# Moving the weight-fold evacuations from ScalarE to VectorE, and the layer-norm scalars from VectorE to ScalarE

### Which function is being tuned?

```python
def _layernorm(x, axis=-1, eps=1e-5):
    m = jnp.mean(x, axis=axis, keepdims=True)
    v = jnp.var(x, axis=axis, keepdims=True)
    return (x - m) / jnp.sqrt(v + eps)
...
        B, S, E = (2, 4096, 2048)
        H, D, M = (16, 128, 1024)
...
        normed_q = rms_norm(query_input, norm_query_w)     # query_input = _layernorm(x)
        proj = normed_q @ W_in.T
        q = proj.reshape(B, S, H, D) @ W_q.T
        k = stored_patterns @ W_k.T
        v = stored_patterns @ W_v.T
        b = jax.nn.sigmoid(beta)
        scores = jnp.einsum('bshd,hmd->bhsm', q * b, k)
        probs = jax.nn.softmax(scores, axis=-1)
        attn_out = jnp.einsum('bhsm,hmd->bshd', probs, v)
        retrieved = rms_norm(attn_out.reshape(B, S, H * D), norm_retrieved_w)
        return retrieved + query_input
...
    x = x + attn(_layernorm(x))
    x = x + ffn(_layernorm(x))      # silu(gate) * up, then down, int8 weights
```

### Which lines change?

VectorE instead of ScalarE copies the folded halves out of PSUM. The three 128x1 operations behind the square roots, until now on VectorE between two handovers, run on ScalarE. The order in which the passes emit their parts is otherwise kept.

```diff
@@ emit_fold
                 if h >= 1:
-                    wait(Rt, cS, fold_evac_val[h - 1][hf])
+                    wait(Rt, cV, fold_evac_val[h - 1][hf])
...
-                wait(Rs, cT, t1)
-                t2 = cS.tick()
-                Rs(lambda En, d=dst3, s=src3, hf=hf:
-                   En.activation(d[:, hf * 8:hf * 8 + 8, :],
-                                 s[:, hf * 8:hf * 8 + 8, :], AF.Copy).then_inc(cS.h, 1))
+                wait(Rv, cT, t1)
+                t2 = cV.tick()
+                Rv(lambda En, d=dst3, s=src3, hf=hf:
+                   En.tensor_copy(d[:, hf * 8:hf * 8 + 8, :],
+                                  s[:, hf * 8:hf * 8 + 8, :]).then_inc(cV.h, 1))
@@ B_S2
             Rs(lambda En, W=W: En.sqrt(wrk[:, W + 10:W + 11],
                                        wrk[:, W + 8:W + 9]).then_inc(ss.h, 1))
-            b_sqrt_val[j] = t
-
-        def B_V1b(j):
-            W = 32 + j * 16
-            wait(Rv, ss, b_sqrt_val[j])
-            chain2_val[j] = VC(
-                lambda En, W=W: En.tensor_mul(wrk[:, W + 11:W + 12], wrk[:, W + 10:W + 11],
-                                              wrk[:, W + 13:W + 14]),
-                lambda En, j=j, W=W: En.tensor_mul(bbs[:, j:j + 1], wrk[:, W + 9:W + 10],
-                                                   wrk[:, W + 13:W + 14]),
-                lambda En, j=j, W=W: En.tensor_scalar(a1s[:, j:j + 1], wrk[:, W + 9:W + 10],
-                                                      1.0, None, ALU.add),
-                final=cV)
-
-        def B_S2b(j):
...
-            wait(Rs, cV, chain2_val[j])
+            wait(Rs, ss, t)
+            t = ss.tick()
+            Rs(lambda En, W=W: En.mul(wrk[:, W + 11:W + 12], wrk[:, W + 10:W + 11],
+                                      wrk[:, W + 13:W + 14]).then_inc(ss.h, 1))
+            Rs(lambda En, j=j, W=W: En.mul(bbs[:, j:j + 1], wrk[:, W + 9:W + 10],
+                                           wrk[:, W + 13:W + 14]))
+            Rs(lambda En, j=j, W=W: En.add(a1s[:, j:j + 1], wrk[:, W + 9:W + 10], 1.0))
+            wait(Rs, ss, t)
             if j >= 2:
                 wait(Rs, cT, tr_val[j - 2])
@@ the loop
                 B_S2(k - 1)
-                B_V1b(k - 1)
-                B_S2b(k - 1)
                 B_T1(k - 1)
```

More of the change, by code:

```diff
@@ L374, in B_S2 @@
         def B_S2(j):
+            xt = f32v(O_XT[j % 3], 2048)
+            nqs = bfv(O_NQS[j % 2], 2048)
             W = 32 + j * 16
@@ L380, in B_S2 @@
                                        wrk[:, W + 8:W + 9]).then_inc(ss.h, 1))
-            b_sqrt_val[j] = t
-        def B_V1b(j):
-            W = 32 + j * 16
-            wait(Rv, ss, b_sqrt_val[j])
-            chain2_val[j] = VC(
-                lambda En, W=W: En.tensor_mul(wrk[:, W + 11:W + 12], wrk[:, W + 10:W + 11],
-                                              wrk[:, W + 13:W + 14]),
-                lambda En, j=j, W=W: En.tensor_mul(bbs[:, j:j + 1], wrk[:, W + 9:W + 10],
-                                                   wrk[:, W + 13:W + 14]),
-                lambda En, j=j, W=W: En.tensor_scalar(a1s[:, j:j + 1], wrk[:, W + 9:W + 10],
-                                                      1.0, None, ALU.add),
-                final=cV)
-        def B_S2b(j):
-            xt = f32v(O_XT[j % 3], 2048)
-            nqs = bfv(O_NQS[j % 2], 2048)
-            W = 32 + j * 16
-            wait(Rs, cV, chain2_val[j])
+            wait(Rs, ss, t)
[6 more added lines that the diff above has]
+            wait(Rs, ss, t)
             if j >= 2:
@@ L435, in _build_nc @@
         b_ld_val = [None] * NT
-        b_sqrt_val = [None] * NT
-        chain2_val = [None] * NT
         win_ld[0], win_ld[1] = pre_win_ld
```

### Where does the old version spend its time?

How to read it: one execution, slowest core, us unless ns; L and a number is a source line. 1 busy time by engine, 2 the same in 40 slices (tenths; PEclk the granted TensorE clock), 3 DMA queues, 4 the chain that set the end, 5 groups by cost and what they waited for, 6 DMA issues and landing times.

```text
span 2130.3 us, 20654 instructions; the slowest of 8 cores (2113.3 to 2130.3 us)
## 1 busy us (share of the span) xinstructions
PE 1805.5 (85%) x8488; PEld 839.6 (39%) x8488; DVE 211.2 (10%) x447; ACT 633.5 (30%) x604; POOL 176.6 (8%) x239
## 2 busy tenths in 40 slices
PE   3489678888811799999999999999998969899795
PEld 2434333434301344444444444444443424344342
DVE  3300000000078000000000000000000020100202
ACT  4741365665565111111111111111113212222120
POOL 3200110000012000000000000000000010000101
PEclk8679868888855899999999999999998989989898
DMA  9600320000043222212222221222213131321302
GB/s 286 193 1 1 97 81 0 1 1 1 1 177 138 79 79 80 72 67 79 79 79 79 79 72 67 79 79 80 79 40 109 40 99 40 79 65 36 109 20 60
DMA packets 42370, 154.67 MB, mean 73 GB/s; under 512 B 6181, under 2 KB 6182, under 8 KB 36902
## 3 DMA queue, kind: packets, MB, share of 16 engines
q0 software_dynamic: 23984, 84.00, 11.8%
q1 hardware_dynamic: 18294, 69.35, 10.1%
HBM read 103.10 MB, written 16.78 MB: 56 GB/s over the span
## 4 chain that ended last, share of the span: by engine, by line
PE 79%; ACT 8%; DMA 6%; DVE 4%; issue 3%; POOL 1%; SPq 0%; DVEq 0%; ACTq 0%; POOLq 0%
PE PS L967 21%; PE PS L982 20%; PE PS L1107 19%; PE PS L484 5%; PE PS L578 3%; PE PS L593 2%; DMA out<-arena 2%; DMA arena<-patT 2%; ACT arena L622 2%; PE PS L642 1%; PE PS L615 1%; PE PS L609 1%; ACT arena L332 1%; ACT arena L404 1%; ACT arena L461 1%
## 5 line engine op out<-in xcount | busy, mean ns | idle before, releaser
L1107 PE MATMUL PS<-arena 128*128 128x512 bf16 x1956 | 453.4, 387 | 53.1 <-DVE arena L1046 42.8
L967 PE MATMUL PS<-arena 128*128 128x512 bf16 x2048 | 455.1, 381 | 5.5 <-DMA arena<-wu 5.5
L982 PE MATMUL PS<-arena 128*128 128x512 bf16 x1984 | 438.7, 379 | 0.0
L1107 PEld LDWEIGHTS PS<-arena 128*128 128x128 bf16 x1956 | 193.8, 99 | 297.5 <-issue 75.7
L967 PEld LDWEIGHTS PS<-arena 128*128 128x128 bf16 x2048 | 200.8, 98 | 249.1 <-issue 9.1
L991 ACT ACTIVATE arena<-PS,sgc_s 128x1024 bf16<-128x1024 f32 x64 | 71.3, 1114 | 735.5 <-PE PS L976 735.5
L982 PEld LDWEIGHTS PS<-arena 128*128 128x128 bf16 x1984 | 194.3, 98 | 233.9
L1074 ACT ACTIVATE arena<-arena 128x2048 bf16<-128x2048 int8 x64 | 121.7, 1909 | 351.5 <-PE PS L1096 342.1
L622 ACT ACTIVATE arena<-PS 128x1024 bf16<-128x1024 f32 x128 | 129.3, 1024 | 61.7 <-PE PS L609 61.6
L999 DVE TENSOR_TENSOR arena<-arena 128x1024 bf16<-128x1024 bf16 x64 | 44.3, 693 | 851.3 <-ACT arena L994 851.3
L484 PE MATMUL PS<-arena 128*128 128x512 bf16 x496 | 117.1, 390 | 8.2 <-ACT arena L461 8.2
(11 more groups left out here) (110 smaller groups left out, 935.5 us busy)
## 6 DMA issues: line engine op xcount, KB each, us to landing
arena<-wg POOLq DMA_DIRECT2D x64, 512.0 KB, 3.4
arena<-wu POOLq DMA_DIRECT2D x64, 512.0 KB, 4.2
arena<-win SPq DMA_DIRECT2D x16, 1024.0 KB, 7.5
arena<-x SPq DMA_DIRECT2D x16, 1024.0 KB, 8.1
arena<-wd SPq DMA_DIRECT2D x64, 256.0 KB, 2.6
arena<-patT SPq DMA_DIRECT2D x16, 512.0 KB, 4.3
x1sp<-arena SPq DMA_DIRECT2D x8, 1024.0 KB, 4.2
arena<-x1sp POOLq DMA_DIRECT2D x32, 256.0 KB, 4.9
```

Of the source, the lines that this page charges most:

```text
L967: En.matmul(PG[:, half * 512:half * 512 + 512], wgb[:, hc * 128:(hc + 1) * 128], x1nT3[:, hc, half * 512:half * 512 + 512], start=(hc == 0 ...
L982: En.matmul(PU2[:, half * 512:half * 512 + 512], wub[:, hc * 128:(hc + 1) * 128], x1nT3[:, hc, half * 512:half * 512 + 512], start=(hc == ...
L1107: En.matmul(PS[:, j * 512:(j + 1) * 512], fuse3[:, ic, j * 128:(j + 1) * 128], wdb[:, c * 512:(c + 1) * 512], start=(ic == 0), stop=(ic == ...
```

### How fast was the old version?

| | us |
|---|---|
| time, median of 2 runs | 2124.04 (2121.77 to 2126.31) |
| time of the profiled execution | 2131.86 |
| its span, slowest core (0) | 2130.3 |
| TensorE busy | 1805.5 (85%) |
| ScalarE busy | 633.5 (30%) |
| VectorE busy | 211.2 (10%) |
| GpSimd busy | 176.6 (8%) |

### What was predicted before the run?

ScalarE was taken to bound the old pass; the new one is a closed ring of 15.3 us against about 10.9. 31 us over 7 passes plus 5 to 6 for the first tile: about +37, 2160 us, range 2145 to 2178.

### What happened to the run time?

Run time went up by 1.7%.

| | before | changed |
|---|---|---|
| time, median | 2126.84 us | 2162.28 us |
| ratio to before | | 1.0169 (95% interval 1.0152 to 1.0186) |
| span of the profiled execution | 2130.3 us | 2159.4 us |
| first stage ends, median of the 8 cores | 108.9 us | 141.4 us |

A forecast was written before the change was run, and what follows sets the result against it.

The forecast's parts named there:

- The statistics enter the path, the new pass is a ring of 15.3 us: First-stage loop: evacuations on VectorE precede the tile's statistics, closing the pass into a ring of 15.3 us against about 10.9.
- One f32 evacuation of 1,024 columns on VectorE takes 1.2 us: Fold evacuations: each 1024-element f32 copy put at 1.2 us, from a 2048 bf16 copy of 1.22; four take 4.9 us.
- copies of 0.7 us: Fold evacuations on VectorE: if the f32 copy runs at 0.7 us, the total is nearer +27 us.
- +31 us in 7 passes: First-stage loop: each of 7 passes grows by 4.4 us, 31 us in all.
- The first tile 5 to 6 us later: Start of the loop: the first tile's statistics also come behind four evacuations, 5 to 6 us later.
- The handover to VectorE was about 1 us of the old pass: Old pass: the removed VectorE handover took about 1 us, already counted in the sums.
- No later stage gives it back: After the changed stage: a barrier follows, so no later stage regains the total of about +37 us.
- the forecast +37: Whole kernel: total loss of about +37 us from the longer passes and the later first tile.
- VectorE's copies may be held up by GpSimd's casts, +50 us: Fold evacuations: if GpSimd's casts hold up VectorE's copies, passes grow by up to 2 us each, +50.
- The way to not slower, 2096 us: First-stage loop: statistics in effect overtake evacuations, ScalarE's 4 us relief counts in 7 passes, 2096 us; VectorE's fixed order opposes it.
- The 4 us of ScalarE per pass: First-stage loop: ScalarE bounds the old pass, and the change frees some 4 us of it per pass.

### Why was the prediction right?

The main cause: in VectorE's queue the statistics of a tile came to stand behind the four fold evacuations of the pass. The evacuations wait for folds, the folds stand behind the transposes of the tile before on TensorE, those wait for its scaling, and that for its statistics. Work that had run beside the pass was closed into a ring, and a pass went from 10.7 to 15.0 us (medians of the cores). That this order makes the loss is shown from both sides. With the kernel before left as it was and only a wait added, that VectorE starts the statistics after the pass's evacuations on ScalarE, the time was 1.0157 of before (1.0131 to 1.0183), against 1.0169 for the change. With the change left as it was and only the statistics emitted ahead of the folds, it was 0.9951 of before (0.9936 to 0.9967), with VectorE busy just as long, 62.8 us against 62.5 us. With two of the four evacuations ahead of the statistics and two behind, the pass lay between, at 12.6 us: just the two later evacuations, 2.4 us, had left the ring.

Point by point, as the prediction had it:

- **The statistics enter the path, the new pass is a ring of 15.3 us.** Right. Measured 14.98 us. The terms, predicted and read in one pass of the changed kernel: end of transposes to first evacuation 0.95 and 0.96 us; four evacuations 4.9 and 4.62 us (4.85 in another pass); statistics with their chain 4.2 and 4.1 us; roots and scalars on ScalarE 1.0 and 0.87 us; scaling 2.1 and 2.1 us. The evacuations were counted as 4 full copies in a row, and they nearly are: the copies are back to back in VectorE's queue.
- **One f32 evacuation of 1,024 columns on VectorE takes 1.2 us.** Right, 1.215 us median, all 32 between 1.214 and 1.226 us. The choice was not worked out, though: the row it was taken from, a copy of 2,048 bf16 columns in 1.22 us, goes with 1.2 us if the time follows the bytes and with 0.7 us if it follows the columns. Both values were named, and that the higher one came is in part luck. The Trainium skill, page "VectorE: DVE Perf Modes", section "Why PSUM operands drop a tier", says that with an operand in PSUM the engine runs f32 at its plain rate and other data at twice that at most; the trace agrees, since 1,024 f32 columns cost as much as the 2,048 bf16 columns of the other copy out of PSUM (1.219 us). For copies of 0.7 us the prediction gave +27 us without the working: 0.5 us less in each of four copies and 7 passes is 14 us, and with the first tile about +21. It comes to +27 if the folds, 0.9 us a half on TensorE, then set the pace, which the prediction doesn't say. No run has such copies.
- **+31 us in 7 passes.** On the median core 7 times 4.23 is 29.6 us: 1 to 2 us too much, mostly in the evacuations and the scalars.
- **The first tile 5 to 6 us later.** The direction was right, the size wrong: the first scaling started at 29.6 to 31.7 us on the cores against 27.1 to 27.8 us, 1.9 to 3.9 us later on the same core, median 2.9. The first tile's statistics came 8 us and more later. But the first scaling of the kernel before also stood behind four evacuations, on ScalarE, and the new path adds only the statistics behind them. With the statistics ahead of the folds, the first scaling started at 21.7 to 22.7 us. The two measured terms, 29.6 and 2.9, add up to the 32.5 us of the stage.
- **The handover to VectorE was about 1 us of the old pass.** Somewhat less: with the three one-column operations alone moved to ScalarE, a pass was 0.7 us shorter (medians of the cores).
- **No later stage gives it back.** Right as far as the last barrier: 32.5 us behind the first stage, 33 us there. About 3 us of the total of 35 to 36 us come on top, and no run locates them. That the total came within 1 to 2 us of the forecast +37 is partly luck, for the stage's own loss was put 4 us too high, and these 3 us were in no term.
- **VectorE's copies may be held up by GpSimd's casts, +50 us.** This didn't happen. A cast of 1.89 us ran inside the stretch of four copies (95.40 in 94.71 to 99.33), and no copy took more than 1.226 us.
- **The way to not slower, 2096 us: statistics overtaking the evacuations in effect.** It didn't happen, because the order in the queue holds: idle before the statistics is 0.0 in the changed kernel, so their tile had long landed. The Trainium skill, page "PSUM — Partial Sum Buffer", section "Engine vs sequencer instructions", says that VectorE's and ScalarE's queues are strictly first in, first out; the trace agrees with that number. When the order was changed in the program, the gain came: 2116.91 us, not the 2096 us put beside it, since the loads of `W_in` (7.6 us) and their casts (1.9 us) then bound the pass, at 9.7 us on the median core.

The 4 us of ScalarE per pass, which the prediction's best case counted in full, were never all to be had, for ScalarE did not bound the old pass alone, as the prediction had it. In the pass that it shows, ScalarE was busy 7.9 of 10.97 us and stood idle 3 us, for TensorE (1.30 and 0.34) and VectorE (1.41), and the DMA engines were already 0.91 busy. With the evacuations off ScalarE and the order mended, a pass was 1.1 us shorter than before (medians of the cores), not 4.

Where the expected relief of ScalarE went: ScalarE's busy time in the stage fell from 62 to 38 us, and it stood idle for it, 10.1 us in one pass, waiting for VectorE. Of the two halves of the change, the evacuations alone made it 1.0188 of before (1.0141 to 1.0236), and the scalars alone 0.9985 (0.9962 to 1.0009), with the first stage 6.2 us shorter: the second half is sound in the stage, though its gain in the whole time isn't clear of noise. Beside the evacuations it makes the ring 0.4 us shorter (14.98 against 15.34 us a pass).

### What carries over to other kernels?

Before work is moved to an idle engine, look at what stands behind it in that engine's queue, and whether what it waits for depends on that: VectorE at 36% (33 of 91 us) was slack only because its own work ran a pass ahead. The time of a pass is then the sum of the ring, not the largest busy time, and it can be summed from rows before anything runs. Where such a move is wanted, emit the work that runs ahead first; and check the loads, which were the next bound here after 1.1 us per pass.

### What did the runs show of the hardware?

- Multiplies of two 128x1 columns on VectorE last until the end of a GpSimd cast that started before them, and copies out of PSUM don't. In the kernel before, timeline rows in which the two meet:

```profile
47.41 1.90 POOL L303 CAST arena<-arena 128x2048 bf16<-128x2048 f32 x1 [0.79 <-DMA arena<-win]
47.50 1.81 DVE L389 TENSOR_TENSOR bbs_s<-wrk_s 128x1 f32<-128x1 f32 x1
...
68.56 1.90 POOL L303 CAST arena<-arena 128x2048 bf16<-128x2048 f32 x1 [0.29 <-PE PS L318]
69.83 0.63 DVE L387 TENSOR_TENSOR wrk_s<-wrk_s 128x1 f32<-128x1 f32 x1 [5.29 <-ACT wrk_s L379]
```

  The multiply takes 0.16 us alone, and here 1.81 and 0.63 us, each to the moment at which the cast ends (49.31 and 70.46). The Trainium skill, page "SBUF — State Buffer", section "SBUF: two separate sides", says that a VectorE operation with two inputs in SBUF shares a port pair with GpSimd under an exclusive lock, which whichever starts first holds for its whole instruction; the trace agrees, and the copies with one PSUM input (1.214 to 1.226 us, with or without a cast beside them) are the other side of it. On the profiled core the multiplies took 6.6 us over the 8 tiles, where 16 times 0.16 is 2.6. So these 4 us are probably part of why the scalars gained on ScalarE; no run separates them from the handover.
- A multiply of 128x1 by a column on ScalarE takes 0.294 us, a square root of 128x1 there 0.203 us.
- With the statistics first, the stage had a granted TensorE clock of 0.85 of full speed (the higher level being 2.4 GHz), against 0.65 with the ring and 0.73 before. No run shows what of the gain the clock gives.
